# The order of the last three up products of a batch: banks 6, 5, 7 in place of 7, 6, 5

## The diff under test

The up products of slot 24b+40 are issued in the order of tiles 2, 1, 3 (banks 6, 5, 7), and VectorE multiplies them by the gates in the same order. The counts that the semaphores wait for follow: `hidden_at` gives the place of each tile among VectorE's products, and the tuple in `hidden` that among the up products. Tiles keep their banks, and the last batch keeps its own order.

```diff
-            return (MT + 1) * b + ((1, 5, 4, 3, 2) if b < B - 1 else (1, 3, 4, 5, 2))[n]
+            return (MT + 1) * b + ((1, 4, 3, 5, 2) if b < B - 1 else (1, 3, 4, 5, 2))[n]
...
                     if (b := due(slot, "ups_b")) is not None and b < B - 1:
-                        up_part(b, 3, 7)
                         up_part(b, 2, 6)
                         up_part(b, 1, 5)
+                        up_part(b, 3, 7)
...
-                        dve.wait_ge(s["u1_psum"], MT * b + ((1, 4, 3, 2)[n] if b < B - 1 else n + 1))
+                        dve.wait_ge(s["u1_psum"], MT * b + ((1, 3, 2, 4)[n] if b < B - 1 else n + 1))
...
                     if (b := due(slot, "ups_b")) is not None and b < B - 1:
-                        hidden(b, 3, 7)
                         hidden(b, 2, 6)
                         hidden(b, 1, 5)
+                        hidden(b, 3, 7)
```

## The computation

```python
def _experts(x_flat, Wg, Wu, Wd):
    g = jax.nn.silu(jnp.einsum('nc,eci->nei', x_flat, Wg))
    u = jnp.einsum('nc,eci->nei', x_flat, Wu)
    return jnp.einsum('nei,eic->nec', g * u, Wd)
...
    shared = jnp.mean(_experts(xf, sWg, sWu, sWd), axis=1)
...
    comb = jnp.sum(jax.nn.one_hot(topk_i, E, dtype=xf.dtype) * topk_p[..., None], axis=1)
    routed = jnp.einsum('ne,nec->nc', comb, _experts(xf, Wg, Wu, Wd))
```

## The kernel as it stood

| | before |
|---|---|
| median of 3 runs, us | 1188.51 (1187.63 to 1191.41) |
| profiled execution's own time, us | 1191.02 |
| its span in the trace, us | 1188.9 |
| TensorE (PE) busy, us | 1038.8 (87%) |
| VectorE (DVE) busy, us | 934.9 (79%) |
| ScalarE (ACT) busy, us | 646.3 (54%) |
| GpSimd (POOL) busy, us | 306.4 (26%) |
| shares of the chain that ended last | PE 31%, DVE 20%, ACT 8%, issue 8%, DMA 3% |

### Profiler output for the unedited kernel

One profiled execution on the slowest core, in us unless ns is written; L12 is line 12 of the kernel. 1 busy time (PEld: TensorE's weight loads), 2 busy tenths in 40 slices (PEclk: granted clock), 3 DMA queues, 4 the chain that ended last, 5 costly groups with the idle time before them and its releaser, 6 DMA issues.

```text
span 1188.9 us, 19124 instructions
## 1 busy us (share of the span) xinstructions
PE 1038.8 (87%) x6701; PEld 663.6 (56%) x6701; DVE 934.9 (79%) x1425; ACT 646.3 (54%) x1208; POOL 306.4 (26%) x371
## 2 busy tenths in 40 slices
PE   6669999999977887989889988998998999999887
PEld 6457877877833433454554454464455456456454
DVE  6847888888648778689899999989989998755434
ACT  3647767757354443466546645655546564563632
POOL 2056454545040420420331042042032121000000
PEclk9669999999988777899989999999999999999998
DMA  7658777777246426226524543443643541230010
GB/s 188 214 169 259 221 218 238 226 234 237 88 153 138 175 75 155 75 96 135 143 91 125 135 124 116 103 135 107 142 131 104 116 104 34 54 59 26 20 46 18
DMA packets 99788, 155.40 MB, mean 131 GB/s; under 512 B 27144, under 2 KB 56144, under 8 KB 99632
## 3 DMA queue, kind: packets, MB, share of 16 engines
q1 hardware_dynamic: 76560, 77.50, 25.0%
q0 software_dynamic: 22976, 76.43, 21.0%
q10 hardware_dynamic: 160, 0.26, 0.1%
HBM read 127.41 MB, written 13.64 MB: 119 GB/s over the span
## 4 chain that ended last, share of the span: by engine, by line
PE 31%; DVE 20%; ACT 8%; issue 8%; DMA 3%; SPq 1%; POOL 0%; DVEq 0%; ACTq 0%
PE bank L1339 7%; DVE neg_max L1935 4%; ACT probs L1670 3%; PE bank L1368 3%; DVE sc_state L305 3%; PE bank L1431 2%; PE bank L1389 2%; PE bank L1422 2%; PE bank L1426 2%; PE bank L1345 2%; ACT L1670 1%; DVE sc_y L322 1%; PE bank L1347 1%; DVE sc_ub L315 1%; DMA q_all<-turned_rows 1%
## 5 line engine op out<-in xcount | busy, mean ns | idle before, releaser
L1670 ACT ACTIVATE probs<-bank 128x1024 f32<-128x1024 f32 (+1 forms) x192 | 169.1, 880 | 227.5 <-PE bank L1345 161.4
L1935 DVE TENSOR_REDUCE neg_max<-bank 128x2 f32<-128x1024 f32 (+3 forms) x256 | 202.2, 811 | 86.5 <-PE bank L1345 50.7
L1339 PE MATMUL bank<-q_all,kk 49*128 49x512 f32 (+3 forms) x1024 | 196.8, 483 | 36.3 <-ACT probs L1670 28.4
L215 POOL DMA_DIRECT2D sc_bc_wide<-scan_bc x128 | 72.9, 572 | 390.6 <-DVE sc_ub L298 198.2
L1339 PEld LDWEIGHTS bank<-q_all,kk 49*128 49x128 f32 x1024 | 84.5, 189 | 132.1 <-ACT probs L1670 65.3
L802 PE MATMUL bank<-xcol,wst 128*128 128x256 f32 x624 | 149.9, 384 | 0.6 <-ACT xcol L864 0.6
L305 DVE TENSOR_TENSOR_SCAN sc_state<-sc_a,sc_ub 128x1024 f32<-128x1024 f32 x64 | 145.9, 2279 | 0.0
L1389 PE MATMUL bank<-kr,q_all 48*128 48x512 f32 (+3 forms) x512 | 111.3, 469 | 36.0 <-DVE neg_max L1935 35.8
L923 POOL DMA_INDIRECT xrow<-sorted_in,token_of x78 | 101.7, 1304 | 119.5 <-PE bank L789 64.2
L802 PEld LDWEIGHTS bank<-xcol,wst 128*128 128x128 f32 x624 | 114.2, 193 | 13.6 <-issue 0.9
L948 DVE SCALAR_TENSOR_TENSOR hid<-bank,wst,gel 128x256 f32<-128x256 f32 x156 | 67.3, 473 | 36.5 <-issue 23.2
(11 more groups left out here) (341 smaller groups left out, 1726.5 us busy)
## 6 DMA issues: line engine op xcount, KB each, us to landing
sc_bc_wide<-scan_bc POOLq DMA_DIRECT2D x128, 512.0 KB, 5.2
wst<-in_wexp SPq DMA_DIRECT2D x39, 512.0 KB, 3.7
rec_wide<-head_recips SPq DMA_DIRECT2D x31, 256.0 KB
p_t<-gates_turned SPq DMA_DIRECT2D x14, 512.0 KB, 6.4
q_all<-p_t SPq DMA_DIRECT2D x48, 128.0 KB, 4.4
q_all<-q_kind SPq DMA_DIRECT2D x46, 128.0 KB, 4.6
sorted_out<-xrow SPq DMA_DIRECT2D x7, 640.0 KB, 6.9
rows_all<-in_x SPq DMA_DIRECT2D x8, 256.0 KB, 4.3
```

The costliest lines, as they stand in the source:

```text
L1339: mm(bank[1][:, par, at:at + n], kk[rows, b % 2, kt * P:(kt + 1) * P], q_all[rows, quad // 2 % 3, pair, kt * P:L].bitcast(F32), start=(at ...
L1670: af(probs[:, slot % RING, :, 0:width], bank[1][:, :, 0:width], ACT.Exp, scale=0.125).then_inc(s["p_ready"], 1)
L1935: last = v.tensor_reduce(neg_max[:, quad % 2, pr:4:2, i], bank[0][:, :, at:at + (i + 1) * P], AX, ALU.max, negate=True)
```

## A guess before measuring

The prediction took TensorE's wait for ScalarE's copy of bank 7 as the limit: at most 7.0 us off, 1181.5 us. It took 7 x 0.6 = 4.2 us off 1188.5, giving 1184.3 us, between 1180.8 and 1188.6.

## On the chip

Change in run time: -0.53%.

The changed kernel takes 1183.63 us (median of 18 runs, 1177.09 to 1188.28) against 1189.78 us of the kernel before beside it (18 runs, 1186.52 to 1193.07). The ratio is 0.9947, with a 95% interval of 0.9932 to 0.9962: about 6.2 us less. It lies inside the forecast range, and the forecast was 1184.3 us.

What follows compares the result with a forecast made beforehand.

Steps and rivals of the forecast that it cites:

- forecast range: Whole kernel: predicted time between 1180.8 and 1188.6 us.
- The mechanism: Up products of seven batches: TensorE waits for ScalarE's copy out of bank 7, 7.0 us together; banks 6 and 5 needn't.
- banks 6 and 5 are free in time: Same slot: VectorE was done with bank 5 at 664.10 us, bank 6 just before, so both can be filled at once.
- sized at 0.95 us: Ahead of the up products: TensorE sat idle 0.95 us, so it ends the slot up to 0.95 us earlier.
- 0.35 us of it back two slots later: Scores two slots later: part of 0.95 us is lost to the maxima rows' transfer, leaving an estimated 0.6 us a batch.
- The forecast's worry: Two slots later: if the maxima rows' transfer is last in every batch, nothing is saved and the time stays at 1188.5 us.
- forecast of 4.2 us off: Seven batches: 0.6 us saved in each, 7 x 0.6 = 4.2 us off 1188.5 us.
- stated bound of 7.0 us: Seven batches: at most the whole wait for the copy goes, 7.0 us off, 1181.5 us.
- forecast way to a slower time: Gate transfers issued sooner delay the scan's row loads, about 0.5 us a batch: 1192 us; slower by over 0.3%, chance 0.09.
- VectorE's order: VectorE's products in the same slot: they can follow TensorE's, so its next reduction of maxima starts earlier; no size given.

## Review

### Why the prediction was right

The main cause is one wait of TensorE per batch. Bank 7 held the transposed maxima until ScalarE had copied them out, and the first of the three up products needed bank 7, so all three stood behind the copy. The other two write to banks 6 and 5, which in six of seven batches VectorE released before TensorE came to them. Issued first, they fill the wait. With that wait alone put back into the changed kernel, the time returned to 0.9995 of the kernel before (0.9977 to 1.0013), against 0.9947 (0.9932 to 0.9962) for the change, which took 6.2 us off 1189.78 us.

Point by point:

- The mechanism was forecast and held: the idle time ahead of the up products, 7.0 us in seven waits, fell to 0.5 us in one.
- That banks 6 and 5 are free in time was argued from a single batch. It holds in six; in the fourth batch VectorE was behind a scan step of 2.27 us, TensorE waited 0.49 us for bank 6, and the scores two slots later came 0.48 us sooner instead of the 1.02 to 1.55 us of the others. Even this was lost at once: VectorE's reduction of the maxima began 5.88 us behind the transpose of the maxima before and after the change, TensorE waited for it, and one slot further the batch had saved 0.01 us.
- The wait was sized at 0.95 us, its idle time in the trace. That was too small: in the first batch, from the transpose's start to the first up product's start it was 1.22 us and became 0.11 us, and the scores of the next slot follow 0.11 us sooner behind that product (2.78 us became 2.67 us). That makes 1.22 us there, and 1.21 to 1.23 us in five of the seven batches. The difference to 0.95 us is about the time of the transpose itself, 0.28 us in the records: with a matmul ready behind it, that one starts after 0.11 us; ahead of a wait, the whole 0.28 us is spent before the idle time is counted. The Trainium skill's page "TensorE: Matmul & The Clock Gate" (section "Step-by-step: what each phase is for") says that one matmul's drain overlaps the next one's fill, while an isolated matmul can't hide it. The trace agrees in so far as the next matmul started 0.11 us behind the start of one recorded as 0.28 us.
- The forecast then took 0.35 us of it back two slots later, where the transfer of the maxima's rows, whose start doesn't move, was thought to land as late as the scores could start; ScalarE's exponential and VectorE's reduction were thought to move with TensorE. This step was mis-sized, and it named the wrong engine. At the scores two slots later 1.13 us a batch were left (7.91 / 7), one slot further 1.01 us (7.07 / 7), not 0.6 us. What was taken back went mostly to VectorE: its reduction, which had waited for TensorE, now stood behind VectorE's own products, and came 0.92 to 1.01 us sooner in the first, second and fifth batch, 1.21 and 1.22 us in the third and sixth, and not at all in the fourth. In the second batch, the one that the forecast was read from, the scores did wait for the transfer after the change, but the wait ended 1.02 us earlier than before, not at the old time: the transfer had landed by 3.66 us after its start (662.02 to 665.68). That the trace of before named the transfer was no sign that it set the time. There the weight load of the scores showed 0.70 us of idle time ended by the transfer; in the fourth batch the same load showed the same 0.70 us with no transfer named:

```profile
863.48 0.33 PEld L1339 LDWEIGHTS bank<-q_all,kk 49*128 49x128 f32 x4 [0.70 <-issue]
```

  ScalarE's exponential had kept TensorE just as long, as the chain of waits of the kernel before shows for that batch (start, duration, what it was):

```profile
664.06 0.60 ACT probs L1670
664.65 0.16 ACT turned_rows L1682
664.81 0.04 issue
664.86 2.84 PE bank L1426 x6
667.70 0.63 PE bank L1339 x4
668.33 0.23 PE bank L1389 x4
668.57 0.23 PE bank L1345 x2
668.80 0.02 issue
668.82 0.61 ACT probs L1670
669.43 0.14 issue
669.56 1.13 PE bank L1339 x4
```

  The three up products, 2.84 us, stood on the chain there, and the scores two slots later were released by the exponential that followed them, not by the transfer. The forecast's worry was not empty, though: with the tiles in their old order and the banks exchanged, the transfer landed late in one batch, and that batch kept 0.60 us.
- The forecast of 4.2 us off and the measured 6.2 us differ by these two sizes, which err in the same direction; the 7.07 us of the traces lie within the measured interval (4.5 to 8.1 us off). The two times, 1184.3 and 1183.63 us, lie closer than that by luck: the kernel before took 1189.78 us beside the changed one, and the forecast counted from 1188.5 us. The stated bound of 7.0 us was no bound, since it summed idle times: six of the seven batches saved more than the idle time of their wait (0.99 to 1.56 us, against 0.95 to 1.29 us).
- The forecast way to a slower time, gate transfers that start sooner and delay the scan's rows, did not come. VectorE waited for those rows once in the whole span, 14.2 us after the change and 15.2 us before, and both waits fall into the first 100 us, far ahead of the first batch with the change.
- VectorE's order was forecast as something that can follow, without a price. With TensorE's order alone the kernel took 1187.12 us, ratio 0.9965: VectorE then began with the product that was issued last, its reduction of the maxima came 0.23 to 0.57 us later than in the changed kernel, and one slot further the traces save 4.33 us where the change saves 7.07 us. With VectorE's order alone nothing was gained (0.9997). With the old order of the tiles in the exchanged banks the time was 0.9940. So the order of banks on TensorE is the cause, and VectorE's order keeps it from being paid back in part; how much that part is in time is open, as the intervals of 0.9965 and 0.9947 overlap.

What bounds the place now is not the same in every batch. In the second batch the chain of waits of the changed kernel is this, with the columns start, duration and what it was:

```profile
659.95 1.20 ACT L1670
661.15 0.10 issue
661.25 0.60 ACT probs L1670
661.85 0.15 ACT turned_rows L1682
662.00 0.02 issue
662.02 3.66 DMA q_all<-turned_rows
665.68 0.04 issue
665.72 1.13 PE bank L1339 x4
```

TensorE's up products are no longer on it: ScalarE's table load (line 1670), its exponential, the copy and the transfer follow one another, and then the scores start. In this batch a still better order of the products would gain nothing up to that point; that is read from the chain and was not tried. In the fourth batch VectorE's products and its reduction stand on the chain, and in the fifth to the seventh TensorE's up products still do.

### What to carry to other kernels

When several results go into several buffers and one of the buffers is still held by another engine, issue the work for the free buffers first, and let the consumer take the results in the same order; otherwise it starts with the result that comes last, and what stands behind it on that engine comes late. To price such a wait, take the distance from start to start in the trace, not the idle time: a short instruction ahead of the wait counts with its whole recorded time, which could have overlapped the next one. Follow the saving one step past the place where it shows: here VectorE's reduction, which had waited for TensorE, became the later of the two and took part of it back, in one batch of seven all of it. And a wait's name two slots later is no floor until its own landing time has been looked at.

### What the runs showed of the hardware

The 16-column transpose took 0.28 us in the records of these seven slots, before and after, but 0.11 us from its start to the next matmul's start when that one stood ready behind it. The wait for the copy was long because of where the copy stands on ScalarE: behind an exponential of 0.60 us, and that behind a table load of 1.28 us, since the activations of the gate products just ahead (lines 1701 and 1703) use another function. The Trainium skill's page "ScalarE: Activation LUTs" (section "What ACT_TABLE_LOAD costs") gives about 1283 ns for the load, and the trace agrees: 1283 ns as the mean of line 1670's 14 loads. That page of the Trainium skill adds a drain of about 1380 ns to each switch; here the exponential started 1.30 us after the load's start, so no such drain stood between the load and it.
